# Attention block over sixteen images: the loop over pairs of batches written out on five engines

## The chip, the cores and the metric

The kernel runs on one core of a Trainium2 chip, as one launch. The metric is the device time of that core in microseconds (us), the median of several executions; less is better. One more execution was taken with the profiler on, and all rows below come from it.

## What is computed

The input is x of 16 images, 512 channels and 32 x 32 = 1024 positions, in float32. Each image goes through a group norm, a 1x1 projection to q, k and v, attention with 8 heads of 64 channels over the 1024 positions, an output projection, and a sum with the normalised input:

```python
xf = x.reshape(b, c, -1)
xn = group_norm(xf, gamma, beta)                  # 32 groups, eps 1e-5
qkv = jnp.einsum('oc,bct->bot', w_qkv, xn) + b_qkv[None, :, None]
h = qkv_attention(qkv, NUM_HEADS)                 # softmax(q.k / 8) . v, heads of 64
h = jnp.einsum('oc,bct->bot', w_proj, h) + b_proj[None, :, None]
return (xn + h).reshape(b, c, *spatial)
```

Batches do not depend on one another.

## The kernel before

The program is written engine by engine: `sync` (SP, all DMAs), `gpsimd` (POOL), `scalar` (ACT), `vector` (DVE) and `tensor` (PE) each have their own straight list of instructions, and they meet only in semaphores that count up and are never reset. The order of all work is that of the source.

Numbers are carried as pairs of float16 tensors, a high and a low part, so that each product in TensorE is three matmuls (`three`, lines 800 to 802) or two (the scores, lines 892 and 893).

The unit of order is `phase(b, p)`: batch b, pair of heads p, with four pairs to a batch and so 64 phases in all, numbered g = 4b + p. A phase has eight rounds (r = 0 to 7) of two steps each. On PE a step has four matmuls for the scores of this pair (`score`), on every second step four for the row maxima of the next pair (`max_pass`, line 871), 24 small ones of numerators by v for the step before (`weigh`, lines 908 to 916), and half a projection tile (`tile`): q and k of the pair after next, v of the next batch, or the output projection of the batch before. So the phases of one batch do the group norm and the projections of the next and the output projection of the last, and nothing drains between batches. At the end of a phase PE has one step in which it waits: `max_pass(g + 2, p, 0)` needs PSUM that DVE frees with line 661 (`max_row`), and that stands on DVE behind the low part of a projection tile (line 634 or 628), which needs the high part from ACT (line 504 or 499).

SP loads the next x into `x_sb` at p = 0 (line 303), 2 MB that go out as four DMAs at the start of each batch; it also moves q and k into the layout for the scores (line 269), transposes results (line 283), and loads and stores `stage`.

Batch 0 and batch 15 are written out before and after the loop (they leave out what has no batch before or after). The fourteen batches between are a hardware loop on each of the five engines, lines 337, 485, 579, 762 and 993: seven passes over a body of two batches, an odd one and an even one, since buffers alternate by batch. In that body g is an expression of a register, and a wait such as this one has to work out its value first:

```python
pe.wait_ge(exp_done, g * STEPS + s)
```

Passes begin with batches 1, 3, 5, 7, 9, 11 and 13. The branch back is taken at the end of batches 2, 4, 6, 8, 10 and 12, six times; into batch 1, from an odd to an even batch, and into batch 15 the program runs on without one.

Of the kernel before, what the change touches and what calls it, by code (L numbers as in the profile page):

```python
# [19 lines left out]
B, C, T = 16, 512, 1024  # L20
# [3 lines left out]
PAIRS = HEADS // 2  # L24
# [12 lines left out]
def attention_block_kernel(nc, x, gamma, beta, w_qkv_t, b_qkv, w_proj_t, b_proj, out):  # L37
# [11 lines left out]
    with ctx:  # L49
# [194 lines left out]
        def _(sp):  # L244
# [33 lines left out]
            def turn_half(g, p, u):  # L278
                half = slice(u * HALF, (u + 1) * HALF)
                sp.wait_ge(att_lo, 2 * g + u + 1)  # L280
                sp.sem_inc(turn_begun, 1)
                for dst, src in ((ah, att_qh), (al, att_ql)):
                    sp.dma_start_transpose(dst[:, p, half].rearrange("c (n t) -> c n t", t=P),
                                           src[:, u, :, :, :].rearrange("t n h d -> t (n h d)")).then_inc(att_turned[u], 16)
# [6 lines left out]
            def store(bo, at, a, j):  # L291
                sp.wait_ge(out_ready, OB * bo + CT * a + j + 1)
                sp.dma_start(out_v[at, :, j, a * HALF:(a + 1) * HALF], stage[:, j, :]).then_inc(stage_free[j], 16)

            def phase(b, at, ahead, p, vpar, first, last):
                g = b * PAIRS + p
                par = p % 2
                start = first and p == 0
                has_next = not (last and p == PAIRS - 1)
                if p == 0 and not last:  # L300
                    for c in range(CT):
                        sp.wait_ge(xl_done, CT * b + c + 1)
                        sp.dma_start(x_sb[:, c, :], x_v[ahead, :, c, :]).then_inc(x_loaded[c], 16)
                if p in (1, 2) and not first:
                    store(b - 1, at, p - 1, CT - 1)
                if p == 1:
                    if not first:
                        sp.wait_ge(out_summed, OB * (b - 1) + CT)
                        sp.sem_inc(turn_begun, 1)
                    turn_half(g - 1, 0, 0)  # L310
                if p == 2:
                    if not first:
                        sp.wait_ge(out_summed, OB * b)
                        sp.sem_inc(turn_begun, 1)
                    turn_half(g - 2, 0, 1)
                    turn_half(g - 1, 1, 0)
                if has_next:
                    stack_pair(g + 1, 1 - par)
                if p < 2 and not first:
                    load_again(b - 1, at, p)  # L320
                if not (start or p == 1):
                    turn_half(g - 1, (p - 1) % PAIRS, 1)
                if p >= 2:
                    turn_half(g, p, 0)
                if p < 2 and not first:
                    store(b - 1, at, p, 0)
                    store(b - 1, at, p, 1)
                if has_next:
                    stack_max(g + 1, 1 - par)
                if p < 2 and not first:  # L330
                    store(b - 1, at, p, 2)
# [2 lines left out]
            stack_max(0, 0)  # L334
            for p in range(PAIRS):
                phase(0, None, 1, p, 0, True, False)
            with sp.Fori(0, (B - 2) // 2) as i:
                before, odd, even, after = [sp.snap(i * 2 + k) for k in range(4)]
                for p in range(PAIRS):
                    phase(odd, before, even, p, 1, False, False)  # L340
                for p in range(PAIRS):
                    phase(even, odd, after, p, 0, False, False)
            for p in range(PAIRS):
                phase(B - 1, B - 2, None, p, 1, False, True)
            turn_half(B * PAIRS - 1, PAIRS - 1, 1)
# [10 lines left out]
        def _(pool):  # L356
# [80 lines left out]
            def phase(b, p, vpar, first, last):  # L437
                g = b * PAIRS + p
                start = first and p == 0
                norm = p == 1 and not last  # L440
                if norm:
                    save_next(b)
                    affine_form(b + 1)
                low_numerators(g, POOL_STEPS[0])
                if norm:
                    normalise(0)
                    normalise(1)
                if not start:
                    finish_half(g - 1, 1)
                if norm:  # L450
                    normalise(2)
                    normalise(3)
                if p < 2 and not first:
                    for j in range(CT):
                        pool.wait_ge(x_again[j], 16 * (2 * (b - 1) + p + 1))
                low_numerators(g, POOL_STEPS[1])
                if p < 2 and not first:
                    residual(b - 1, p)
                if norm:
                    take_next(b, first)  # L460
                if p < 2 and last:
                    for c in (2 * p, 2 * p + 1):
                        pool.wait_ge(xl_done, CT * b + c + 1)
                        nc.gpsimd.tensor_scalar(x_sb[:, c, :], x_sb[:, c, :], bproj[:, c:c + 1], None,
                                                ALU.add).then_inc(last_resid, 1)
                low_numerators(g, POOL_STEPS[2])
                if norm:
                    for c in range(3):
                        low_normalised(b + 1, c)
                else:  # L470
                    finish_half(g, 0)
                low_numerators(g, POOL_STEPS[3])
                if norm:
                    low_normalised(b + 1, 3)
                    finish_half(g, 0)
# [6 lines left out]
            pool.wait_ge(bproj_ready, 1)  # L482
            for p in range(PAIRS):
                phase(0, p, 0, True, False)
            with pool.Fori(0, (B - 2) // 2) as i:
                b = i * 2 + 1
                for p in range(PAIRS):
                    phase(b, p, 1, False, False)
                for p in range(PAIRS):
                    phase(b + 1, p, 0, False, False)  # L490
            for p in range(PAIRS):
                phase(B - 1, p, 1, False, True)

# [1 line left out]
        def _(act):  # L495
# [44 lines left out]
            def phase(b, p, vpar, first, last):  # L540
                g = b * PAIRS + p
                start = first and p == 0
                norm = p == 1 and not last
                for r in range(KT):
                    if r > 0:
                        tile_high(b, p, r - 1, vpar, first, last)
                    elif p > 0:
                        tile_high(b, p - 1, KT - 1, vpar, first, last)
                    else:
                        v_high(b, vpar, KT - 1)  # L550
                    numerators(g, 2 * r, first=start)
                    high_numerators(g, 2 * r, first=start)
                    if norm and r == 4:
                        act.wait_ge(qk_summed, QK * PAIRS * (b + 1))
                    if norm and r in (4, 5):
                        high_normalised(b + 1, 0 if r == 4 else 1)
                    numerators(g, 2 * r + 1, first=start)
                    if r == 0 and not start:
                        read_half(g - 1, 1, 1)
                    if r in (2, 4, 6):  # L560
                        read_half(g, r // 6, (r // 2 - 1) % 2)
                    high_numerators(g, 2 * r + 1, first=start)
                    if norm and r in (5, 6):
                        high_normalised(b + 1, 2 if r == 5 else 3)
# [11 lines left out]
            act.wait_ge(w_split_l, 2 * CT)  # L576
            for p in range(PAIRS):
                phase(0, p, 0, True, False)
            with act.Fori(0, (B - 2) // 2) as i:
                b = i * 2 + 1  # L580
                for p in range(PAIRS):
                    phase(b, p, 1, False, False)
                for p in range(PAIRS):
                    phase(b + 1, p, 0, False, False)
            for p in range(PAIRS):
                phase(B - 1, p, 1, False, True)
            read_half(LAST, 1, 1)
# [2 lines left out]
        def _(dve):  # L590
# [168 lines left out]
                    max_reduce(1, 0)  # L759
            for p in range(PAIRS):  # L760
                phase(0, p, 0, True, False)
            with dve.Fori(0, (B - 2) // 2) as i:
                b = i * 2 + 1
                for p in range(PAIRS):
                    phase(b, p, 1, False, False)
                for p in range(PAIRS):
                    phase(b + 1, p, 0, False, False)
            for p in range(PAIRS):
                phase(B - 1, p, 1, False, True)
            low_numerators(LAST, STEPS - 1)  # L770
# [11 lines left out]
        def _(pe):  # L782
# [207 lines left out]
            pe.wait_ge(bproj_ready, 1)  # L990
            for p in range(PAIRS):
                phase(0, p, 0, True, False)
            with pe.Fori(0, (B - 2) // 2) as i:
                b = i * 2 + 1
                for p in range(PAIRS):
                    phase(b, p, 1, False, False)
                for p in range(PAIRS):
                    phase(b + 1, p, 0, False, False)
            for p in range(PAIRS):
                phase(B - 1, p, 1, False, True)  # L1000
            weigh(B - 1, PAIRS - 1, STEPS - 2, 1)
# [40 lines left out]
```

## Time and profile before

| | us |
|---|---|
| median of 3 runs | 3440.42 (3439.87 to 3443.06) |
| profiled execution | 3440.79 |
| its span, first to last instruction | 3438.9 |
| PE matmul busy | 3328.4 (97% of the span) |
| DVE busy | 2631.3 (77%) |
| ACT busy | 2452.9 (71%) |
| POOL busy | 1525.2 (44%) |

The span is what the rows cover; 1.9 us of the profiled execution lie outside it. Granted clock is the share of full speed that TensorE was given over a stretch: 1.00 is 2.4 GHz, 0.50 is 1.2 GHz, and a value between is a mean over a stretch that holds both. Busy PE time is modelled from pipelined matmuls, so times are best read from the starts: a 512-column matmul starts some 0.215 us after the one before while its own bar is 0.38 us long.

### The profile page before, as it was taken

The page shows a single profiled execution, that of the slowest core. Times are in us where ns is not written, and L with a number is a line of the kernel's source. Part 1 is how long each engine was busy: PE and PEld are TensorE (multiplying, and loading weights), DVE is VectorE, ACT ScalarE, POOL GpSimd, SP SyncE. Part 2 cuts the span into 40 slices and gives each one's busy share as a digit, 9 for nine tenths or more (in the row PEclk, how much of TensorE's full clock was granted, in tenths as well). Part 3 has the DMA queues.
Part 4 walks back from the last instruction along what each step waited for, and adds up shares of the span by engine and source line. Part 5 has one row for each costly group of instructions (what it writes and reads, how often), then busy time and mean ns, then how long its engine had stood idle before and what let it go on. Part 6 is the DMA issues. An engine that isn't in the chain of part 4 may idle for free.

```text
span 3438.9 us, 93392 instructions
## 1 busy us (share of the span) xinstructions
PE 3328.4 (97%) x37040; PEld 1780.8 (52%) x37040; DVE 2631.3 (77%) x2277; ACT 2452.9 (71%) x2761; POOL 1525.2 (44%) x1019
## 2 busy tenths in 40 slices
PE   5999999999999999999999999999999999999998
PEld 2455555555555555555555455555555555555554
DVE  6878778777787777877777687876878778787775
ACT  2777777767777677776777777776777767777776
POOL 2443636345353453634436254353533626345442
PEclk9999999999999999999999999999999999999999
DMA  2222232232322423313223132222223231241231
GB/s 92 66 54 72 78 84 60 57 90 64 84 66 48 109 47 82 82 35 106 63 72 81 48 90 61 75 78 69 73 60 81 69 87 58 57 103 51 60 79 47
DMA packets 249869, 243.71 MB, mean 71 GB/s; under 512 B 159296, under 2 KB 159296, under 8 KB 249408
## 3 DMA queue, kind: packets, MB, share of 16 engines
q1 hardware_dynamic: 249408, 237.36, 27.3%
q8 instruction: 314, 5.14, 0.6%
q14 instruction: 147, 1.20, 0.1%
HBM read 69.22 MB, written 33.55 MB: 30 GB/s over the span
## 4 chain that ended last, share of the span: by engine, by line
PE 93%; issue 2%; ACT 2%; DVE 2%; POOL 0%; DMA 0%; SPq 0%; DVEq 0%; ACTq 0%; POOLq 0%
PE sc L892 12%; PE sc L893 12%; PE proj L800 12%; PE proj L802 12%; PE proj L801 12%; PE o_acc L908 8%; PE side L871 8%; PE o_acc L916 7%; PE o_acc L910 7%; ACT ph L527 1%; ACT p L520 1%; PE sc L800 1%; PE sc L801 1%; PE sc L802 1%; ACT vh L504 1%
## 5 line engine op out<-in xcount | busy, mean ns | idle before, releaser
L520 ACT ACTIVATE p<-sc 128x1024 f32<-128x1024 f32 x1024 | 1049.1, 1024 | 843.1 <-PE sc L893 832.2
L381 POOL TENSOR_TENSOR pl<-p,ph 128x1024 f16<-128x1024 f32 x252 | 539.1, 2139 | 1607.1 <-ACT ph L527 1603.9
L654 DVE TENSOR_REDUCE max_all<-side 128x2 f32<-128x2048 f32 x512 | 1169.5, 2284 | 67.1 <-PE side L871 66.9
L527 ACT ACTIVATE ph<-p 128x1024 f16<-128x1024 f32 x1024 | 1082.4, 1057 | 33.2
L671 DVE TENSOR_TENSOR pl<-p,ph 128x1024 f16<-128x1024 f32 x772 | 1025.8, 1329 | 22.8 <-ACT ph L527 22.8
L892 PE MATMUL sc<-q_cross,k_cross 128*128 128x512 f16 x2048 | 778.6, 380 | 30.6 <-issue 14.6
L893 PE MATMUL sc<-q_main,k_main 65*128 65x512 f16 x2048 | 780.7, 381 | 0.0
L908 PEld LDWEIGHTS o_acc<-vh,ph 128*128 128x128 f16 x8192 | 544.6, 98 | 278.1 <-issue 213.0
L908 PE MATMUL o_acc<-vh,ph 128*128 128x65 f16 x8192 | 635.9, 194 | 0.5 <-ACT ph L527 0.5
L910 PE MATMUL o_acc<-vl,ph 128*128 128x64 f16 x8192 | 630.8, 194 | 1.8 <-issue 1.8
L910 PEld LDWEIGHTS o_acc<-vl,ph 128*128 128x128 f16 x8192 | 533.1, 98 | 65.0 <-issue 2.6
L628 DVE SCALAR_TENSOR_TENSOR nat_l<-proj,bq,nat_h 128x512 f16<-128x512 f32 x248 | 186.2, 751 | 385.3 <-ACT nat_h L499 385.2
L916 PE MATMUL o_acc<-vh,pl 128*128 128x65 f16 x8192 | 416.7, 193 | 0.8 <-DVE pl L671 0.6
L802 PE MATMUL proj<-xh,wq_l 128*128 128x512 f16 x992 | 376.5, 380 | 0.0
L801 PE MATMUL proj<-xl,wq_h 128*128 128x512 f16 x992 | 376.3, 379 | 0.0
L800 PE MATMUL proj<-xh,wq_h 128*128 128x512 f16 x992 | 376.3, 379 | 0.0
L892 PEld LDWEIGHTS sc<-q_cross,k_cross 128*128 128x128 f16 x2048 | 204.3, 100 | 270.9 <-issue 22.7
L871 PE MATMUL side<-nat_h 64*128 64x512 f16 x2048 | 311.9, 383 | 31.0 <-DVE max_row L661 27.3
L893 PEld LDWEIGHTS sc<-q_main,k_main 65*128 65x128 f16 x2048 | 200.7, 98 | 230.6 <-issue 1.3
L916 PEld LDWEIGHTS o_acc<-vh,pl 128*128 128x128 f16 x8192 | 317.2, 98 | 1.2 <-DVE pl L671 1.2
L431 POOL TENSOR_TENSOR att_qh<-att,inv_sum 128x512 f16<-128x512 f32 x127 | 231.3, 1821 | 161.5 <-DVE inv_sum L678 161.5
L634 DVE TENSOR_TENSOR vl<-proj,vh 128x512 f16<-128x512 f32 x121 | 83.7, 692 | 219.3 <-ACT vh L504 219.3
(107 smaller groups left out, 3387.2 us busy)
## 6 DMA issues: line engine op xcount, KB each, us to landing
x_sb<-x SPq DMA_DIRECT2D x64, 512.0 KB, 6.6
stage<-x SPq DMA_DIRECT2D x120, 256.0 KB, 4.3
y<-stage SPq DMA_DIRECT2D x120, 256.0 KB, 2.0
q_cross<-nat_h SPq DMA_DIRECT2D x128, 128.0 KB, 2.3
q_cross<-nat_l SPq DMA_DIRECT2D x128, 128.0 KB, 2.3
k_cross<-nat_l SPq DMA_DIRECT2D x128, 128.0 KB, 2.6
k_cross<-nat_h SPq DMA_DIRECT2D x128, 128.0 KB, 2.7
q_main<-nat_h SPq DMA_DIRECT2D x128, 128.0 KB, 2.7
```

The costliest lines, as they stand in the source:

```text
L520: nc.scalar.activation(p32[:, s % 2, :, :], sc[:, :, :], ACT.Exp, scale=1.0 / MS).then_inc(exp_done, 1)
L527: nc.scalar.activation(ph[:, s % RING, :, :], p32[:, s % 2, :, :], ACT.Copy).then_inc(ph_done, 1)
L654: nc.vector.tensor_reduce(max_all[:, :, n], side[:, :, :, :].rearrange("p h k t -> p h (k t)"), axis=AX.X, op=ALU.max).then_inc(max_reduce ...
L671: nc.vector.tensor_tensor(pl[:, s % RING, :, :], p32[:, s % 2, :, :], ph[:, s % RING, :, :], ALU.subtract).then_inc(pl_done, 1)
L800: mm(bank, wh, mh, start=c == 0, stop=False)
L801: mm(bank, wh, ml, start=False, stop=False)
L802: last = mm(bank, wl, mh, start=False, stop=c == CT - 1)
L892: mm(sc[:, k, :], k_cross[:, par, h, keys], q_cross[:, par, h, queries], start=True, stop=False)
L893: last = mm(sc[:, k, :], k_main[:, par, h, keys], q_main[:, par, h, queries], start=False, stop=True)
L908: mm(o_acc[:, n * OW:(n + 1) * OW], ph[:, s % RING, k, queries], vh[:, vpar, st + k, head, 0:OW], start=st + k == 0 and n == 0, stop=False ...
L910: mm(o_acc[:, n * OW:n * OW + D], ph[:, s % RING, k, queries], vl[:, vpar, st + k, head, :], start=False, stop=False, skip_group_check=True)
L916: last = mm(o_acc[:, n * OW:(n + 1) * OW], pl[:, s % RING, k, queries], vh[:, vpar, st + k, head, 0:OW], start=False, stop=st + k == KT - ...
```

## The change

All five `Fori` loops become Python loops over b from 1 to B - 2, so the program of each engine holds all sixteen batches. Every wait value, buffer index and DMA address that was worked out from the loop register is a constant. Order of work, tiles, buffers, semaphores and the two written-out ends are as they were.

```diff
@@ sync @@
-            with sp.Fori(0, (B - 2) // 2) as i:
-                before, odd, even, after = [sp.snap(i * 2 + k) for k in range(4)]
+            for b in range(1, B - 1):
                 for p in range(PAIRS):
-                    phase(odd, before, even, p, 1, False, False)
-                for p in range(PAIRS):
-                    phase(even, odd, after, p, 0, False, False)
+                    phase(b, b - 1, b + 1, p, b % 2, False, False)
@@ gpsimd, scalar, vector, tensor (the same edit in each; here tensor) @@
-            with pe.Fori(0, (B - 2) // 2) as i:
-                b = i * 2 + 1
+            for b in range(1, B - 1):
                 for p in range(PAIRS):
-                    phase(b, p, 1, False, False)
-                for p in range(PAIRS):
-                    phase(b + 1, p, 0, False, False)
+                    phase(b, p, b % 2, False, False)
```

## Rows read from the trace of the kernel before

**Rows 1.** The page, busy time: us, share of span, count, by engine.
```profile
PE 3328.4 (97%) x37040; PEld 1780.8 (52%) x37040; DVE 2631.3 (77%) x2277; ACT 2452.9 (71%) x2761; POOL 1525.2 (44%) x1019
```

**Rows 2.** Timeline of PE: start, length, instruction, [idle before]. First matmul of batches 1, 2, 3, 5, 14, 15.
```profile
290.96 0.38 PE L892 MATMUL sc<-q_cross,k_cross 128*128 128x512 f16 x1
...
499.42 0.38 PE L892 MATMUL sc<-q_cross,k_cross 128*128 128x512 f16 x1
...
710.29 0.39 PE L892 MATMUL sc<-q_cross,k_cross 128*128 128x512 f16 x1 [2.25 <-issue]
...
1131.46 0.39 PE L892 MATMUL sc<-q_cross,k_cross 128*128 128x512 f16 x1 [2.56 <-issue]
...
3026.64 0.38 PE L892 MATMUL sc<-q_cross,k_cross 128*128 128x512 f16 x1
...
3235.09 0.38 PE L892 MATMUL sc<-q_cross,k_cross 128*128 128x512 f16 x1
```

**Rows 3.** Waits of PE over the loop (290.9 to 3235.1): total us, times, longest.
```profile
PE side L871 <- DVE max_row L661: 25.4, 28, 0.9
PE sc L892 <- issue: 14.6, 6, 2.6
PE o_acc L910 <- issue: 1.8, 2, 1.6
```

**Rows 4.** Windows after batch starts: length, busy by engine, granted clock, DMA share, GB/s.
```profile
499.00:504.00 5.00, 5.00 (x51) 2.48 (x50) 3.75 (x3) 3.30 (x4) 0.00 (x0) 1.00 0.88 313
710.00:713.00 3.00, 2.71 (x16) 0.86 (x17) 1.53 (x2) 1.67 (x3) 0.00 (x0) 0.64 0.89 288
...
1131.50:1134.50 3.00, 3.00 (x36) 1.51 (x37) 1.72 (x2) 2.24 (x3) 0.00 (x0) 1.00 0.83 287
...
1553.00:1556.00 3.00, 3.00 (x29) 1.50 (x30) 2.44 (x3) 2.28 (x3) 0.00 (x0) 0.66 0.91 294
1974.00:1977.00 3.00, 3.00 (x14) 0.78 (x15) 1.98 (x3) 1.62 (x2) 0.00 (x0) 0.50 0.93 298
...
2397.00:2400.00 3.00, 3.00 (x26) 1.30 (x25) 2.53 (x3) 2.13 (x3) 0.00 (x0) 0.51 0.86 307
2818.00:2821.00 3.00, 3.00 (x37) 1.46 (x36) 2.39 (x3) 2.60 (x3) 0.00 (x0) 1.00 0.95 325
```

**Rows 5.** Timeline of PE: the two pauses inside `weigh`, in batches 5 and 13.
```profile
1138.09 0.20 PE L910 MATMUL o_acc<-vl,ph 128*128 128x64 f16 x1 [1.60 <-issue]
...
2822.95 0.20 PE L910 MATMUL o_acc<-vl,ph 128*128 128x64 f16 x1 [0.23 <-issue]
```

**Rows 6.** Timeline of ACT at the first branch back (batch 2 to 3).
```profile
710.84 0.60 ACT L504 ACTIVATE vh<-proj 128x512 f16<-128x512 f32 x1 [2.67 <-issue]
```

**Rows 7.** Timeline, last round of phase 2 in batch 0, which is written out.
```profile
230.98 0.38 PE L802 MATMUL proj<-wq_h,xl 128*128 128x512 f16 x1
...
233.16 0.61 PE L871 MATMUL side<-nat_h 64*128 64x512 f16 x4 [0.82 <-DVE max_row L661]
...
231.50 0.60 ACT L504 ACTIVATE vh<-proj 128x512 f16<-128x512 f32 x1
```

**Rows 8.** The same place in batch 1, which is in the loop.
```profile
439.28 0.38 PE L802 MATMUL proj<-wq_h,xl 128*128 128x512 f16 x1
...
441.54 0.39 PE L871 MATMUL side<-nat_h 64*128 64x512 f16 x2 [0.90 <-DVE max_row L661]
...
439.89 0.60 ACT L504 ACTIVATE vh<-proj 128x512 f16<-128x512 f32 x1
```

**Rows 9.** The page, DMA queue of instructions: packets, MB, share of 16 engines.
```profile
q8 instruction: 314, 5.14, 0.6%
```

**Rows 10.** The same queue in batch 1 (first pass), then batch 3 (second pass).
```profile
q8 instruction: 19, 0.31, 0.7%
...
q8 instruction: 20, 0.33, 0.7%
```

More of the change, by code:

```diff
@@ L484, in _ @@
                 phase(0, p, 0, True, False)
-            with pool.Fori(0, (B - 2) // 2) as i:
-                b = i * 2 + 1
+            for b in range(1, B - 1):
                 for p in range(PAIRS):
-                    phase(b, p, 1, False, False)
-                for p in range(PAIRS):
-                    phase(b + 1, p, 0, False, False)
+                    phase(b, p, b % 2, False, False)
             for p in range(PAIRS):
@@ L578, in _ @@
                 phase(0, p, 0, True, False)
-            with act.Fori(0, (B - 2) // 2) as i:
-                b = i * 2 + 1
+            for b in range(1, B - 1):
                 for p in range(PAIRS):
-                    phase(b, p, 1, False, False)
-                for p in range(PAIRS):
-                    phase(b + 1, p, 0, False, False)
+                    phase(b, p, b % 2, False, False)
             for p in range(PAIRS):
@@ L761, in _ @@
                 phase(0, p, 0, True, False)
-            with dve.Fori(0, (B - 2) // 2) as i:
-                b = i * 2 + 1
+            for b in range(1, B - 1):
                 for p in range(PAIRS):
-                    phase(b, p, 1, False, False)
-                for p in range(PAIRS):
-                    phase(b + 1, p, 0, False, False)
+                    phase(b, p, b % 2, False, False)
             for p in range(PAIRS):
@@ L992, in _ @@
                 phase(0, p, 0, True, False)
-            with pe.Fori(0, (B - 2) // 2) as i:
-                b = i * 2 + 1
+            for b in range(1, B - 1):
                 for p in range(PAIRS):
-                    phase(b, p, 1, False, False)
-                for p in range(PAIRS):
-                    phase(b + 1, p, 0, False, False)
+                    phase(b, p, b % 2, False, False)
             for p in range(PAIRS):
```

## The prediction

> **What bounds the kernel now.** I read the busy line of the page first. PE has matmuls in flight for 97% of the span, DVE, the next one, for 77% [rows 1]. A busy PE need not be a full PE, so the next question is whether anything holds its stream up. I read its waits over the fourteen looped batches. Only three lines are left, 41.8 us in 2944, and just one names another engine: 28 waits of 0.9 us for `max_row` [rows 3]. The other two have "issue" as their releaser, which means that nothing in the profile held PE back; it simply had no instruction. They come 6 times and 2 times. Six is the number of branches back. So PE sets the time, and what the change can win is the time in which PE's own program did not reach it.
>
> The third view is the timeline at the starts of batches, which is how the loop can be priced without a model. From the first matmul of batch 1 to that of batch 2 are 499.42 - 290.96 = 208.46 us; from batch 14 to batch 15 are 3235.09 - 3026.64 = 208.45 us [rows 2]. Neither stretch holds a branch back, one is the first pass and one the last, and they agree to 0.01 us. The twelve batches between, 2 to 13, have the same work and take 3026.64 - 499.42 = 2527.22 us.
>
> **The change, part by part.**
>
> (a) Branches back, six on each engine, go. Twelve batches at 208.46 would be 2501.52 us; they took 2527.22. The difference, 25.70 us, is 4.28 us a branch. Three things make it up. PE idles 2.25 us at the first branch and 2.56 at the second, 14.6 in six [rows 2, 3]. It pauses 1.60 us and 0.23 us inside `weigh`, some 5 to 7 us after two of the branches, 1.8 together [rows 3, 5]. And it runs slowly after the others: the granted clock, 1.00 at a start without a branch, is 0.64, 0.66, 0.50 and 0.51 in the stretches after the branches at 710, 1553, 1974 and 2397, while after those at 1131 and 2818 it stays at 1.00 [rows 4]. That is the 1.2 GHz level, entered each time right after PE stood still. I don't price this third part by itself; 25.70 - 14.6 - 1.8 = 9.3 us are its share along with the ends of the pauses that the idle column doesn't count.
>
> Why I take all of it as won, and none as moved elsewhere: the alternative to a branch at a batch boundary is seen in the same trace. Batch 2 begins at 499.42 with no idle before it, at clock 1.00, while the load of x keeps the DMA engines 0.88 busy [rows 2, 4]; batches 1, 14 and 15 begin with no idle either [rows 2]. With the branch gone, what is late next at a boundary is nothing on PE. ACT loses 2.67 us at the branch too [rows 6], and POOL, DVE and SP have their own branches, but ACT resumed at 710.84, after PE at 710.29, so PE did not wait for it; with PE's branch gone ACT's would be next in line, and it goes too. Bounds for (a): at most 25.70; at least the 14.6 of plain idle time, if the slow stretches and the pauses had causes of their own.
>
> The Trainium skill bears on this in two places. "Runtime: NRT & Kernel Launch", Instruction fetch mechanics, says that instructions are prefetched strictly in sequence and that a taken branch leaving the small window stalls until its page is fetched; the 2.25 us agree with it. "Advanced Engine Details and Errata", Control Flow Timing, gives a compare-and-branch about 108 ns; six of them would be an estimate of 0.65 us, and the sum for (a) would be that instead of 25.70. The time would then be that of the last but one rival below, an estimate of 3440.4 - 0.65 - 2.2 = 3437.6. The idle time of 2.25 us at one branch speaks against this as the whole cost.
>
> (b) Register arithmetic goes: the value of each wait was worked out before it. On most of PE's path it hides behind PE's queue of matmuls. It shows where ACT and DVE answer PE directly. In the last round of phase 2, ACT starts 231.50 - 230.98 = 0.52 us after PE's last matmul of the tile in batch 0, which is written out, and 439.89 - 439.28 = 0.61 us in batch 1, which is looped; PE then waits 0.82 and 0.90 us for `max_row` [rows 7, 8]. So constants give 0.08 us, once in each phase 2 and 3 of fourteen batches: 28 x 0.08 = 2.2 us, against the 28 waits counted [rows 3]. In phases 0 and 1 PE doesn't wait for `max_row` at all, and I take nothing. Bounds: 0, if the 0.08 were a matter of batch 0's other work, and 28 x 0.90 = 25, which would need the whole wait to be register work; the written-out row keeps 0.82 of it, so 2.2 it is.
>
> (c) The program becomes about seven times longer per looped line. PE's instructions come by a DMA queue of their own, 5.14 MB over the run [rows 9]. If the loop body were kept on the core, the second pass would fetch little; it fetched 0.33 MB for batch 3 against 0.31 for batch 1 [rows 10]. So the loop streams its body anew in each pass already, and writing it out adds no traffic: cost 0. What hides the streaming is that it is 0.7% of the DMA engines' time. If that cover failed, one missed block costs what rows 5 show, up to 1.60 us. The bound below nothing is the branch's refetch of a block, already in (a).
>
> (d) SP's address arithmetic and its DMAs: the same DMAs in the same order with constant addresses. SP's waits are ahead of time by the layout of phases, and PE has no wait on a DMA in the loop [rows 3]. 0. The entry into the loop, likewise: batch 1 begins without idle time [rows 2].
>
> Sum: 25.70 + 2.2 = 27.9 us. Against the profiled execution: span 3438.9 - 27.9 = 3411.0, with the 1.9 us outside it 3412.9. The median of the runs is 0.4 below the profiled execution (3440.42 to 3440.79), so 3412.5 us, 0.81% less.
>
> **The rivals.**
>
> Only the branch itself is won. The slow clock comes after a pause of PE, and PE still pauses 0.8 us at the end of phases 2 and 3; if the slow stretches moved to such places rather than went, 14.6 + 1.8 + 2.2 = 18.6 us would be won: 3440.4 - 18.6 = 3421.8. Against it: 28 such pauses stand in the loop, and the clock fell only behind the branches. Chance 0.05.
>
> Fetch pauses in place of branches. In batches 5 and 13 PE ran dry inside `weigh` while x was loading. In straight code each block lies elsewhere relative to that load, so alignments come up that the loop never had. If each of the 14 starts of looped batches had one of 1.60 us, 22.4 us would be given back: 3434.9, within 0.2%. For it: both pauses come when the DMA engines are busiest. Against it: both follow a branch, when nothing had been fetched ahead, and the batches entered without a branch whose lengths I can read are clean to 0.01 us [rows 2]. Chance 0.04.
>
> Slower: the same mechanism everywhere. Its place is every block of PE's program, 314 packets in all [rows 9], its price 1.60 us where the block comes late. 27.9 / 1.60 = 17.4, so from 18 late blocks on the gain is gone, and from (27.9 + 6.9) / 1.60 = 22 on the kernel is slower by over 0.2%; at one block in ten, 31 x 1.60 - 27.9 = 21.7 us are lost: 3462. What speaks for it is only that a longer program can't be met twice. But batch 1 in the loop is met for the first time, by PE as by every engine, and takes 208.46, as the seventh pass does [rows 2]. Chance 0.02.
>
> The branch isn't what costs. If a branch costs next to nothing and the halt at 710 belongs to work that meets there, such as the loads of x and of q and k, the halt stays, and only (b) is won: 3440.4 - 2.2 = 3438.2. Against it: the same work meets at the start of batches 2 and 15 without idle time. Chance 0.03.
>
> More than forecast: the run holds stretches outside the loop whose clock and waits might fall better, some 3 to 8 us in all: 3407 or so. Chance 0.02.
>
> **How the numbers follow.** The forecast has 0.84, the rivals 0.05, 0.04, 0.02, 0.03 and 0.02. Its own width is small: the slow stretches at either end of the program may shift by one (about 2.3 us each way: 9.3 us for the four in the loop), (b) may be 0 or double, and the three runs before spread over 3 us. That is 3408.5 to 3417. To bring in part of the first rival and a few fetch pauses I reach to 3420. About 0.2% (6.9 us) is what a measurement of this kernel can tell from no change. Faster by over that: 0.84 + 0.05 + 0.02 = 0.91; within: 0.04 + 0.03 = 0.07; slower: 0.02.
>
> **What would show it.** Right: every looped batch 208.3 us long (208.46 less 2 x 0.08), no "issue" wait of PE before line 892, the 28 waits for `max_row` at 0.82, the granted clock at 1.00 from batch 2 to the end of batch 14, some 0.31 MB of PE's instructions a batch as before. Wrong: a batch of 209 or more, with "issue" before a line 908 or 910 (fetch pauses) or a clock under 1.00 inside the looped part (the slow stretches moved); or a wait of PE for ACT, DVE or a DMA that rows 3 do not have.

## The result and the profile after

The written-out kernel takes 3407.35 us (median of 5 runs, 3406.71 to 3408.25) against 3440.42 before (5 runs, 3439.36 to 3444.16). The ratio is 0.9903, 95% interval 0.9889 to 0.9916: 33.1 us, 0.96% less. The forecast was 3412.5 with a range of 3408.5 to 3420, so the time lies 1.2 us below the range. What the forecast said of the branches held; the gain was 5.1 us larger, because two terms of its sum were put at nothing or too low.

The starts of batches in PE's timeline, to be read against [rows 2]: batches 1, 2, 3, 14 and 15 (lines have moved by 12, so line 880 is the old 892).

```profile
289.89 0.38 PE L880 MATMUL sc<-q_cross,k_cross 128*128 128x512 f16 x1
...
498.03 0.38 PE L880 MATMUL sc<-q_cross,k_cross 128*128 128x512 f16 x1
...
706.16 0.38 PE L880 MATMUL sc<-q_cross,k_cross 128*128 128x512 f16 x1
...
2995.62 0.38 PE L880 MATMUL sc<-q_cross,k_cross 128*128 128x512 f16 x1
...
3203.76 0.38 PE L880 MATMUL sc<-q_cross,k_cross 128*128 128x512 f16 x1
```

Batch 1 lasts 498.03 - 289.89 = 208.14 us, and the fourteen together 3203.76 - 289.89 = 2913.87, or 208.13 each. No start has idle time before it. PE's waits over that stretch, against [rows 3], are one line:

```profile
PE side L859 <- DVE max_row L652: 23.1, 28, 0.8
```

A window over the whole looped part (granted clock, DMA share and GB/s are the last three columns) and one over the start of batch 3 show a clock of 1.00, where [rows 4] had 0.64:

```profile
289.90:3203.70 2913.80, 2889.52 (x32369) 1550.03 (x32368) 2274.03 (x1974) 2137.53 (x2409) 1337.97 (x896) 1.00 0.28 72
706.20:711.20 5.00, 5.00 (x65) 2.72 (x64) 4.21 (x4) 3.28 (x5) 0.00 (x0) 1.00 0.90 267
```

The queue of PE's code moves a little less than in [rows 9], 23 blocks of 16 KB in all. The register instructions are gone, and so is what was fetched anew at the branches. The second line is batch 1 alone, to be read against [rows 10]:

```profile
q8 instruction: 291, 4.77, 0.6%
...
q8 instruction: 18, 0.29, 0.6%
```

The span went from 3438.9 to 3405.2 us. The starts of batches divide the 33.7: before batch 1, 290.96 - 289.89 = 1.07; batches 1 to 14, 2944.13 - 2913.87 = 30.26; batch 15 and the end, 203.78 - 201.46 = 2.32. Of the 30.26, the branches are the 25.70 of the forecast and the rest is 14 x 0.33 = 4.6 (208.46 to 208.13 in a batch without a branch).

### The profile page after: what moved, and what is told of

Same layout as the page of the kernel before. It is cut to its first block, busy times and chain, and to the rows that moved or that the text cites. A ratio compares the mean times of both kernels' runs of the same rounds, so it can differ in the third digit from the quotient of the medians.

```text
span 3405.2 us, 86257 instructions
## 1 busy us (share of the span) xinstructions
PE 3316.6 (97%) x37040; PEld 1776.8 (52%) x37040; DVE 2628.2 (77%) x2277; ACT 2453.5 (72%) x2761; POOL 1527.5 (45%) x1019
## 4 chain that ended last, share of the span: by engine, by line
PE 93%; ACT 2%; issue 2%; DVE 1%; DMA 0%; POOL 0%; SPq 0%; ACTq 0%; DVEq 0%; POOLq 0%
PE sc L880 13%; PE sc L881 12%; PE proj L788 12%; PE proj L790 12%; PE proj L789 12%; PE o_acc L896 8%; PE side L859 8%; PE o_acc L904 7%; PE o_acc L898 7%; ACT p L514 1%; ACT ph L521 1%; PE sc L788 1%; PE sc L790 1%; PE sc L789 1%; ACT vh L498 1%
## 5 line engine op out<-in xcount | busy, mean ns | idle before, releaser
L428 POOL TENSOR_TENSOR att_qh<-att,inv_sum 128x512 f16<-128x512 f32 x127 | 239.0, 1882 | 161.2 <-DVE inv_sum L669 161.2
```

## The experiments

All start from the written-out kernel (3407.35 us). "Loops" below means the loop of before, put back on the engines named. The kernel before, run beside them, took 3438.5 to 3440.4 us by median. Its single runs went from 3433.6 to 3444.7, with mean granted clocks between 0.998 and 0.996.

**One branch in place of six** (all engines, six batches to a pass, two passes).

```diff
-            for b in range(1, B - 1):
+            with pe.Fori(0, 2) as i:        # on all five engines
+                b = i * 6 + 1
+                for k in range(6):
...
+            for b in range(13, B - 1):
```

> All engines loop again, but as two passes over six batches (1 to 12), batches 13 and 14 written out: one branch back in place of six, twelve batches with register arithmetic in place of fourteen. Theory 1 (4.28 us a branch, 0.33 us a looped batch, both from the two traces): 3407.4 + 4.3 + 12 x 0.33 = 3415.7 us. Rival (the cost belongs to being in a loop, not to the branch; 33.1 us over 14 batches): 3407.4 + 12 x 2.36 = 3435.8 us. The trace should show one idle of PE of 2.2 to 2.6 us, at the start of batch 7.

Measured: 3415.83 us (3415.44 to 3417.49). The rival, a price for being in a loop, is 20 us off. The one halt stands at batch 7:

```profile
1543.70 0.39 PE L900 MATMUL sc<-q_cross,k_cross 128*128 128x512 f16 x1 [2.27 <-issue]
```

That the time met the forecast to 0.2 us is in part luck. In the profiled execution the twelve looped batches take 2504.84 us, 3.3 more than twelve of 208.46, so this branch cost 3.3 us and not 4.28; no slow clock followed it. The last batch is 1.25 us longer than in the written-out kernel (202.71 against 201.46), because a DMA ahead of the last phase took 2.51 us to issue in place of 1.27; the experiment on the placement of the code below comes to that.

```profile
3347.93 2.51 SPq L283 DMA_TRANSPOSE al<-att_ql  x1
```

**Whose branch: only PE loops; all but PE loop.** In each, `Fori(0, 7)` on the engines named and `for b in range(1, B - 1)` on the others.

> Only PE keeps the loop of seven passes; SP, POOL, ACT and DVE are written out. Theory 1 (PE's own branch sets the halt): the 25.7 us of the six branches come back, and of the registers only PE's own, seen in phase 0 as 0.17 us: 3407.4 + 25.7 + 14 x 0.17 = 3435.5 us. Rival (ACT's or another engine's branch sets the halt, PE's is hidden behind its queue): about 3410 us. Phases 2 and 3 should be 52.41 and 52.34 us long if the 0.08 us is ACT's and DVE's register work, 52.49 and 52.42 if it is PE's.

> The mirror image: PE is written out, SP, POOL, ACT and DVE loop. Theory 1 with ACT next in line: ACT comes back some 2.7 us late; PE can cover about 1 us of that with work in hand and then waits for the exponentials, 1.6 us a branch, and 28 x 0.08 us of registers come back: 3407.4 + 6 x 1.6 + 2.2 = 3419.2 us, up to 3428 if the clock falls after each halt. Rival (only PE's branch counts, the others are hidden): 3407.4 + 2.2 = 3409.6 us.

Measured: 3456.86 us (3450.57 to 3463.05) with only PE looping, which is slower than with all five (ratio to before 1.0057, 1.0041 to 1.0074), and 3428.84 (3423.45 to 3429.62) with all but PE. The waits of PE over the looped part, first of the one, then of the other:

```profile
PE sc L880 <- issue: 27.6, 6, 5.2
PE side L859 <- DVE max_row L652: 23.1, 28, 0.8
```

```profile
PE side L867 <- DVE max_row L658: 25.4, 28, 0.9
PE proj L796 <- DVE vl L631: 13.0, 6, 2.6
```

In the second kernel ACT comes back late from its own branch; this is the first one:

```profile
711.11 0.60 ACT L502 ACTIVATE vh<-proj 128x512 f16<-128x512 f32 x1 [3.01 <-issue]
```

Two readings. First, PE's own branch does halt it, and when it doesn't, the others' do: PE then waits 2.2 us at each branch for the low part of v, which DVE makes from ACT's high part. The forecast had 1.6 us a branch and 3419.2, or up to 3428 if the clock fell; it fell behind three of the six waits. The two costs are not additive: 49.5 us for PE's loop alone, 21.5 for the others' alone, 33.1 for all. Second, the registers divide: 28 waits for `max_row` of 23.1 in all with PE looping and of 25.4 with ACT, DVE, SP and POOL looping, so the 0.08 us is the latter's, while phase 0 is 51.98 us long in the one and 51.81 in the other, so that 0.17 us is PE's own.

The forecast for PE alone missed by 21 us. The halt went from 2.4 us, the mean of six, to 4.6. Here is the first branch, PE and SP:

```profile
706.93 0.38 PE L790 MATMUL proj<-wq_h,xl 128*128 128x512 f16 x1
712.34 0.60 PE L880 MATMUL sc<-q_cross,k_cross 128*128 128x512 f16 x1 [5.03 <-issue]
...
703.02 2.91 SPq L303 DMA_DIRECT2D x_sb<-x  x4
```

SP starts the 2 MB load of x 3.9 us before PE's last matmul, and in the kernel before only 0.9 us before it (706.77 to 707.67), because there SP loops, too, and its own branch stands just ahead of that load (taken at 703.87, SP's next instruction at 706.46). PE's code queue shows one block of code at 703.66 and the next at 709.50, 5.8 us apart; in the kernel before they came at 704.42 and 707.42, 3.0 apart. At the other branches they are 4.8 to 6.2 us apart here, and 2.9 to 3.3 there. PE resumes some 2.8 us after the second in both.

**Is it the load of x?** Two ways to hold it back: SP loops along with PE, or SP waits until two steps of the new batch have been scored.

```diff
                 if p == 0 and not last:
+                    if b:
+                        sp.wait_ge(scored, STEPS * g + 2)
                     for c in range(CT):
```

> PE and SP loop, POOL, ACT and DVE are written out. In the run where only PE looped, the load of the next x was issued some 4 us before PE's last matmul ahead of the branch, and PE's second fetch behind the branch came 5.9 us after the first in place of 3.0; with SP looping as well, SP's own branch held that load back to 1 us before. Theory 2 (PE's halt is two fetches of code in a row, which the load of x draws out; SP's branch delays the load): the halts fall back from 4.6 to about 2.4 us and the time to that of the earlier forecast for this case, 3407.4 + 25.7 + 2.4 = 3435.5 us. Rival (the halts are long because ACT and DVE don't pause with PE): it stays at 3457 us.

> Only PE loops, as in the slowest run, but SP starts the load of x in each batch only when two steps of the batch have been scored, so after the branch. Theory 2: fetches 2.8 us apart as where the branch stood in mid-batch, halts of 2.1 us, 6 x 2.1 = 12.6 plus 0 to 10 for slow clock plus 2.4 for registers: 3422 to 3433 us. Rival (x has nothing to do with it): 3457 us.

Measured: 3438.11 us (3434.78 to 3440.94) with SP looping, against 3456.86 without. Adding a second loop made the kernel 19 us faster. SP now starts the load of x 1.0 us before PE's last matmul in place of 3.9. The halts are back at 13.8 / 6 = 2.3 us, though code then came late again after some branches:

```profile
PE sc L882 <- issue: 13.8, 6, 2.6
PE o_acc L900 <- issue: 7.6, 4, 3.5
```

The late load gave 3527.84 us (3521.52 to 3530.8), a miss of nearly 100 us on the time and a hit on the halts:

```profile
PE o_acc L906 <- POOL pl L380: 62.5, 14, 6.8
PE side L861 <- DVE max_row L654: 23.2, 28, 0.8
PE sc L882 <- issue: 14.0, 6, 2.5
```

The halts are 2.3 us, no pauses for code follow, and the first two blocks of code come 3.0 us apart. What I had left out is that SP issues its DMAs one after another: holding back the load of x holds back all that stands behind it, the moves of q and k and the load of `stage`. PE waits in phase 0 of every batch for numerators of POOL, and POOL's waits over the looped part say why; in the written-out kernel this line isn't there:

```profile
POOL pl L380 <- DMA stage<-x: 165.1, 14, 14.1
```

In batch 3 SP issues the load of `stage` 17.5 us after the batch began, against 7.0 us in the written-out kernel. By the program, POOL waits for it before its next numerators. The slow clock behind these waits does the rest (mean granted clock 0.984 to 0.987, against 0.999).

So the time of this run tests neither theory, but the halts of both runs do: where SP's loads start late, they are 2.1 to 2.6 us and not 3.9 to 5.2. Both runs hold back the moves of q and k along with x, and I have no run that holds back x alone. What is shown is that SP's loads in flight at the branch draw the halt out; that x, with 2 MB the first in that queue, is what does it, is argued.

**The branch in the middle of a batch** (loop turned by two phases, six passes, five branches).

```diff
+            for p in (0, 1):
+                phase(1, p, 1, False, False)
+            with pe.Fori(0, 6) as i:
+                ...                          # phases 2, 3 of b; b + 1; phases 0, 1 of b + 2
```

> All engines loop, but the loop is turned by half a batch: it begins at phase 2 of an odd batch, six passes, so five branches back, in the middle of a batch, where x is not being loaded. Twelve batches have register arithmetic. Theory 1 (a branch costs the fetch of its target wherever it stands): PE halts of 2.2 to 2.6 us, 5 x 4.28 + 12 x 0.33 = 25.4: 3432.8 us. Rival (the halt is long because the load of x crowds the DMA engines that bring the code): halts of 1.5 us or less, no second pause inside the numerator products, 3407.4 + 5 x 1.5 + 4.0 = 3418.9 us.

Measured: 3427.1 us (3424.72 to 3430.17), between the two forecasts. The halts are shorter, but not by much, and no pause follows:

```profile
PE sc L927 <- issue: 10.4, 5, 2.1
```

The five halts are 2.0 to 2.1 us, with the two blocks of code 2.8 to 3.2 us apart, and the trace comes to 3.2 us a branch: 19.9 us more than the written-out kernel over the fourteen batches, less 12 x 0.33 for registers, by five. It is tempting to put the 0.3 us by which the halts of the kernel before are longer (2.43 in the mean) down to the load of x. The run with the late load speaks against most of it. The DMA engines moved nothing during its first halt, as the last two columns of this window show, and its halts are still 2.1 to 2.5 us, 2.33 in the mean:

```profile
718.30:720.80 2.50, 0.35 (x2) 0.00 (x0) 1.49 (x2) 0.98 (x2) 0.00 (x0) 1.00 0.00 0
```

By these means, only some 0.1 us of the halt in the kernel before would be the load's. Pauses as in [rows 5], after a branch, show only in kernels that load x there.

**A pause without a branch.** Does the slow clock follow the halt or the branch?

```diff
+                if p == 0 and b in (3, 5, 7, 9, 11, 13):          # SP
+                    sp.wait_ge(v_summed, VB * (b + 1))
+                    sp.dma_start(token[:, :], gamma).then_inc(paused, 16)
...
+                if p == 0 and b in (3, 5, 7, 9, 11, 13):          # PE
+                    pe.wait_ge(paused, 16 * ((b - 1) // 2))
```

> The written-out kernel, no branch and no register, with a pause put where the six branches stood: at the end of batches 2, 4, 6, 8, 10 and 12 SP waits for PE's last tile, moves 2 KB (gamma) into a tile that nothing reads, and PE waits for that before the next batch. Idle of PE of about 2.4 us (0.6 to issue, 1.6 to 1.7 to land). Theory (the slow clock is a result of the pause, whatever made it): of the six starts about four show a granted clock under 1.00 and run 1.5 to 3 us longer, 3407.4 + 6 x 2.4 + 4 x 1.9 = 3429.4 us. Rival (it goes with the branch or the code fetch): clock at 1.00 throughout the middle, 3407.4 + 14.4 = 3421.8 us.

Measured: 3425.21 us (3421.1 to 3429.28), between the two forecasts, with pauses of 1.8 us in place of 2.4. The first of six pauses, the sum of six, and the windows at the starts of batches 2 (no pause), 3 and 5 (pause):

```profile
709.12 0.39 PE L886 MATMUL sc<-q_cross,k_cross 128*128 128x512 f16 x1 [1.72 <-DMA token<-gamma]
```

```profile
PE sc L886 <- DMA token<-gamma: 10.8, 6, 2.3
```

```profile
499.00:504.00 5.00, 5.00 (x61) 2.61 (x59) 4.06 (x4) 3.28 (x5) 0.00 (x0) 1.00 1.01 286
709.00:714.00 5.00, 4.88 (x37) 2.38 (x38) 3.73 (x3) 2.08 (x2) 0.00 (x0) 0.66 0.99 299
...
1128.00:1133.00 5.00, 4.16 (x35) 2.18 (x36) 3.87 (x4) 2.08 (x2) 0.00 (x0) 0.70 0.83 282
```

In the profiled execution all six batches with a pause run slow at the start; phase 0 is 53.4 us long in place of 51.81, and that is 1.6 us more behind a pause of 1.8. A plain wait does it, with no branch and no late code. It doesn't always: in the kernel before, four of six halts were followed by the slow clock, in the turned loop three of five. Single runs of this kernel span 8.2 us with mean clocks of 0.996 to 0.998, which fits a different number of slow starts in each; only one of them has a trace. The Trainium skill, in "TensorE: Matmul & The Clock Gate", What's actually happening, has the low clock as the default that activity releases; these rows agree that standing still is what brings it.

**Placement of the code.** Batch 15 became 2.32 us shorter, although it was written out before, too. SP's timeline ahead of its last phase, before and after:

```profile
3370.18 1.19 SPq L283 DMA_TRANSPOSE ah<-att_qh  x1
3371.41 2.54 SPq L283 DMA_TRANSPOSE al<-att_ql  x1
3373.99 1.41 SPq L275 DMA_DIRECT2D q_main<-max_row  x2
```

```profile
3338.85 1.19 SPq L283 DMA_TRANSPOSE ah<-att_qh  x1
3340.08 1.27 SPq L283 DMA_TRANSPOSE al<-att_ql  x1
3341.39 1.41 SPq L275 DMA_DIRECT2D q_main<-max_row  x2
```

The second transpose took 1.27 us less to issue, `max_row` went out that much sooner, and PE waits for it there. In the kernel before, a block of PE's code was fetched at 3371.4, just as that transpose was issued. In the twelve other kernels here (three of them come below), this transpose took 2.4 to 2.6 us in the five in which a block fell there, and 1.27 in the other seven. It is not a matter of this one place: of all 3584 transposes in the fourteen traces, 572 had a block of PE's code fetched while they were being issued or at most 0.5 us ahead. 354 of these took over 1.8 us, against 11 of the other 3012. PE's instructions decide where blocks fall, so I moved them:

```diff
             gn_group_var(0)
+            for _ in range(226):                  # 452 in the control
+                pe.wait_ge(consts_ready, 6)       # long met; two waits make one instruction
             pe.wait_ge(w_split_l, 2 * CT)
```

> The written-out kernel with 226 waits more on PE that are met at once (113 instructions of its program), put where PE is idle for 23 us in the first 40 us. Nothing else changes but where the blocks of PE's code fall against its work. In every trace with PE's loop unturned one block's fetch met the transposing DMA before the last phase, which then took 2.5 us to issue in place of 1.27, and PE began the last phase 1.25 us later. Theory 3 (that meeting is the cause): 113 more instructions bring a block there again: transpose 2.5 us, phase 2 of batch 15 38.2 us long in place of 36.9, often with slow clock after it: 3407.4 + 1.25 = 3408.6, up to 3410. Rival (chance, or the loop itself): 36.9 us and 3407.4.

> The control for the run before: 226 instructions more in the same place, twice the work for PE's sequencer there, but the blocks of code fall before and after that DMA. Theory 3: transpose 1.27 us, phase 2 of batch 15 36.9 us, 3407.4 us. Rival (added instructions as such slow the start): the first phase of batch 0 begins some us later, and so does everything.

Measured: 3409.12 us (3407.58 to 3409.96), and 3408.47 (3407.94 to 3409.26) for the control. The medians can't tell the two apart. The traces can; the timeline of SP with 113 instructions more:

```profile
3338.55 1.19 SPq L283 DMA_TRANSPOSE ah<-att_qh  x1
3339.78 2.22 SPq L283 DMA_TRANSPOSE al<-att_ql  x1
3342.04 1.41 SPq L275 DMA_DIRECT2D q_main<-max_row  x2
```

Phase 2 of batch 15 is 37.88 us long there, 36.93 in the control, whose transpose takes 1.27. The block could be brought back to that place, and a cost of 0.95 us in that phase came with it. The control's rival is left open: its first phase began at 90.93 us, against 89.43 in the written-out kernel, but in the twelve kernels without these waits it begins anywhere from 88.98 to 90.85.

**What was left on PE's path.** The 28 waits for `max_row` are now all that PE waits for in the middle. They can be filled: the pass that needs `max_row` goes behind work that PE has anyway.

```diff
                     if r > 0:
                         weigh(b, p, 2 * r - 2, vpar)
...
+                    if norm and r == KT - 1:                     # moved from ahead of weigh
+                        pe.wait_ge(gmean_copied, b + 2)
+                    if r == KT - 1 and has_second:               # mixed: here for p < 2
+                        max_pass(g + 2, p, 0)
                     tile(b, p, r, 0, first, last)
+                                                                 # later: here; mixed: p >= 2
```

> The written-out kernel with one step of PE moved: in the last round of a phase the first row-maximum pass of the pair after next goes behind the 24 small matmuls of the step before, 0.7 us later. PE then does that work where it waited for max_row: 30 waits of 0.82 us fall to about 0.2, and the 0.15 to 0.2 us in phases 0 and 1 go. 3407.4 - 30 x 0.65 - 30 x 0.15 = 3383.4 us. Rival (DVE, which gets the maxima 0.7 us later, is then late with the low numerators): no gain, 3407 or more.

> As the run before, but that pass goes behind the half projection tile as well, 2 us later in all. All 24.8 us of waits for max_row go, and what phases 0 and 1 lose there: 3407.4 - 24.8 - 4.5 = 3378.1 us. Rival: DVE starts its 2.28 us reduction 2 us later and PE's numerator products of the next phase wait for it, 1 us in 62 phases: no better than 3407.

> The two moves of the row-maximum pass put together: behind the small matmuls in phases 0 and 1, behind the half tile too in phases 2 and 3. From the phase lengths of the two runs (51.80, 51.43, 51.52, 51.44 = 206.19 us a batch against 206.44): 3381.5 - 14 x 0.25 = 3378.0 us. Rival (the lengths depend on one another through DVE, so that what phase 1 wins phase 2 gives back): 3381.5 us.

Measured: 3383.14 us (3383.0 to 3383.3), 3381.53 (3381.14 to 3381.91) and 3378.12 (3377.76 to 3379.78). The first and the last met their forecasts to 0.3 us. The second missed 3378.1 by 3.4 us: the waits for `max_row` are gone, but phase 1 became 51.68 us long, where the smaller move gives 51.43. The third kernel takes the better move in each phase. It is 0.982 of the kernel before (0.9806 to 0.9833) and beats both kernels. Over its middle, the window shows PE with a matmul in flight for every microsecond:

```profile
288.40:3175.00 2886.60, 2886.60 (x32369) 1552.37 (x32368) 2262.73 (x1975) 2138.78 (x2409) 1340.19 (x896) 1.00 0.29 73
```

## Why the prediction was right, and where it fell short

The prediction was right on the branches, 25.70 of the 33.1 us. The steps that failed are two terms that it put at nothing: the register arithmetic in phase 0, under (b), which is 2.4 us, and the written-out ends of the program, under (c) and (d), which gained 3.4 us. 2.3 of the 3.4 us have a cause that the runs show; 1.07 stay open.

(a) The branches: right in cause and size. The 25.70 us, read from starts of batches, went in full. "None moved elsewhere" held: the fourteen batches are equal to 0.01 us. The 4.28 is a mean of one execution, though. 2.4 us of it is the halt, and the rest is the slow clock and the pauses, which differ from branch to branch and from run to run: one branch in mid-program cost 3.3 us, five in mid-batch 3.2 each. Single runs of the kernel before span 11 us, so it was luck that the profiled execution lay 0.4 us from the median.

(b) Registers: the mechanism was right, the term mis-sized, 2.2 us for 4.6. The 0.08 us in phases 2 and 3 measured as forecast (0.9 to 0.8 in the waits). The step that failed is "in phases 0 and 1 PE doesn't wait for `max_row` at all, and I take nothing". Phase 0 has a wait that I didn't see, before and after:

```profile
545.31 0.38 PE L893 MATMUL sc<-q_main,k_main 65*128 65x512 f16 x1
545.80 0.39 PE L871 MATMUL side<-nat_h 64*128 64x512 f16 x2
```

```profile
543.91 0.38 PE L881 MATMUL sc<-q_main,k_main 65*128 65x512 f16 x1
544.24 0.61 PE L859 MATMUL side<-nat_h 64*128 64x512 f16 x4
```

The starts are 0.49 us apart before, 0.33 after. PE waits for `gmean_copied`, and in the loop it worked out the value of its next wait only then: in the trace of before a register instruction of PE's sequencer stands between the two waits, and in that of after none. The waits view lists no idle there, because a matmul's bar of 0.38 us covers most of the gap. In batch 0, my written-out comparison, other waits hid it. 14 x 0.17 = 2.4 us were missed. That it is PE's own register work shows in phase 0 of the two kernels above, 51.98 us with PE looping and 51.81 with the others.

(c) The longer program: no traffic added, as forecast, and neither of the two fetch rivals came about: not one "issue" wait of PE in the middle. But "cost 0" looked at PE's own stream alone, and moving the blocks moved time elsewhere, here in the program's favour. The Trainium skill says, in "Runtime: NRT & Kernel Launch", Instruction fetch mechanics, that crossing a block is mostly hidden. It is for PE; but in the kernel before one block in the wrong place cost SP's transpose, and PE with it, 1.25 us, and the slow clock behind that idle 1.06 more (62.34 us in the last phase, 61.28 after). The 2.54 us stood in the trace of before; where the blocks of the longer program would fall did not.

(d) SP's DMAs: right in the loop. The written-out end, which I took as unchanged because its source is, gained 2.3 us by (c). The 1.07 us before batch 1 stay open. They arise before batch 0 (its first score starts at 90.62 us before and 89.43 after), and in the kernels here whose work is the same up to there, batch 1 begins anywhere from 289.5 to 291.4 us.

The sum: 3412.5 - 2.4 (phase 0) - 3.4 (the two ends) = 3406.7; the median of the runs after lies 0.4 above the profiled execution, where that of before lay 0.4 below, which gives 0.8 back: 3407.5. The range's lower end allowed for some of this. The case "more than forecast", with 3407 and a chance of 0.02, came true in its number. Its name for the cause, stretches outside the loop, covers 3.4 of the 5.1 us and was given no mechanism. The rival that only the halt is won fell with the clock at 1.00, that the branch doesn't cost fell with the first view after, and slower had no support in any row.

## What to carry to other kernels

Price a hardware loop by the distance between the starts of equal bodies with and without a branch back, not by its idle column: here idle was 14.6 of 25.7 us. On an engine that bounds the kernel, a body that is streamed anyway gains nothing from being looped; if loops must stay, make the body long (six batches in place of two had 24.6 of the 33.1 us), keep bulk loads away from the branch, and don't unroll SP beside a PE that loops. And look for short waits by the starts of pipelined matmuls, since the bars hide gaps shorter than themselves.

## What the runs showed of the hardware

- A taken branch of PE idles it 2.0 to 2.6 us where SP's 2 MB load starts at most 1.0 us before PE's last matmul or not at all until later, and 3.9 to 5.2 us where it starts 3.9 us before. Two blocks of code are fetched one behind the other, 2.8 to 3.6 us apart in the first case and 4.8 to 6.2 in the second.
- Loops on two engines can be cheaper than a loop on one (3438.1 against 3456.9 us): SP's branch delays its loads, which otherwise are in flight while PE's code is fetched.
- Behind a pause of PE of 1.7 to 2.3 us the granted clock can fall to its lower level, at a cost of some 1.6 us on top: six times of six with a plain wait, three of five with a branch in mid-batch.
- A block of PE's code, fetched as a transposing DMA is issued, can lengthen that issue: from 1.27 us to 2.2 to 2.6 ahead of the last phase, and to over 1.8 us in 354 of 572 such meetings in all traces. So adding instructions in one place can move the time of work far behind it.
